# The batch boundary of a fused cross-attention: whose weights, queries, first keys and last contexts are made where

## The diff under test

In the last round of batch 0 TensorE now makes the next queries and first keys ahead of its last product with V, and the last context is transposed behind that product, into a scores bank instead of the key banks. ScalarE splits the next weights in step 3 and takes high queries and first high keys ahead of the last context. The loads of these weights are issued ahead of all of batch 1's contexts. In the first round of batch 1 the sum over the keys of the round before comes one step later, and the waits on the context are by step.

```diff
         def context_banks(n):
...
-            return [k_ps[c][:, :] if n >= LOADS else scores[n % 2][:, c, :] for c in range(DC)]
+            in_keys_banks = LOADS <= n < BATCH * LOADS - 1
+            return [k_ps[c][:, :] if in_keys_banks else scores[n % 2 if n < LOADS else 0][:, c, :] for c in range(DC)]
...
+        def has_next(b, i):
+            return stays_in_batch(i) or b < BATCH - 1
+
+        def next_pair(b, i):
+            return (b, i + 1) if stays_in_batch(i) else (b + 1, 0)
...
             for b in range(BATCH):
+                if b > 0:
+                    sp.wait_ge(w_low, b * PAIRS)
+                    sp.wait_ge(wq_copied, b * PAIRS)
+                    load_weights(0)
                 for n in range(b * LOADS, (b + 1) * LOADS):
...
-                    if n == SLOTS - 1:
+                    if n == SLOTS - 1 and b == 0:
                         load_weights(0)
...
-                    if not is_first(it):
+                    if not is_first(i):
                         load_weights(i)
...
             def body(it, b, i, parity):                      # ScalarE
-                if is_first(i):
-                    if b > 0:
-                        split_weights(it, b, i)
+                if is_first(it):
                     high_queries(it)
                 for j in range(STEPS + 1):
                     if j < STEPS:
                         keys = slice(j * CHUNK, (j + 1) * CHUNK)
-                        if j > 0 or is_first(i):
+                        if j > 0 or is_first(it):
                             high_keys(it, j)
                         stage_keys(it, j)
...
-                    if j == 3 and stays_in_batch(i):
-                        split_weights(it + 1, b, i + 1)
+                    if j == 3 and has_next(b, i):
+                        split_weights(it + 1, *next_pair(b, i))
                     if next_group(b, i, j) is not None:
                         context_high(act, next_group(b, i, j))
-                if stays_in_batch(i):
+                if has_next(b, i):
                     high_queries(it + 1)
                     high_keys(it + 1, 0)
                 if next_group(b, i, STEPS) is not None:
...
             def body(it, b, i, parity):                      # TensorE
-                if is_first(i):
+                if is_first(it):
                     project_q(it, b)
...
-                        pe.wait_ge(ctx_low, DC * (j + 1 if b == 0 else (b + 1) * LOADS))
-                    if j > 0 or is_first(i):
+                        pe.wait_ge(ctx_low, DC * (b * LOADS + j + 1))
+                    if j > 0 or is_first(it):
                         project_k(it, j)
-                    if j == (0 if is_first(i) else 1) and not is_first(it):
+                    if j == 1 and not is_first(it):
                         sum_over_keys(it - 1)
...
                             transpose_context(next_group(b, i, j))
+                    project_q(it + 1, b + 1)
+                    pe.wait_ge(w_low, it + 2)
+                    pe.wait_ge(ctx_low, DC * ((b + 2) * LOADS - 1))
+                    project_k(it + 1, 0)
                     product_with_v(it, b, i, parity, STEPS - 1)
+                    pe.wait_ge(exp_done, 2 * STEPS * (it + 1))
```

## The computation

```python
q = (query @ w_q).reshape(B, Q, HEADS, HEAD_DIM).transpose(0, 2, 1, 3)   # B=2, Q=256
k = (key @ w_k).reshape(B, Kl, HEADS, HEAD_DIM).transpose(0, 2, 1, 3)    # Kl=4096
v = (value @ w_v).reshape(B, Kl, HEADS, HEAD_DIM).transpose(0, 2, 1, 3)
scores = jnp.einsum('bhqd,bhkd->bhqk', q, k) * scale
attn = jax.nn.softmax(scores, axis=-1)
out = jnp.einsum('bhqk,bhkd->bhqd', attn, v)
out = out.transpose(0, 2, 1, 3).reshape(B, Q, HEADS * HEAD_DIM)
return out @ w_o
```

## Baseline

| | us |
|---|---|
| time, median of 3 | 1379.91 |
| the profiled execution, its own time | 1378.64 |
| its span in the trace | 1376.9 |
| TensorE (PE) busy in the span | 1269.1 (92%) |
| ScalarE (ACT) busy | 880.6 (64%) |
| VectorE (DVE) busy | 865.0 (63%) |
| GpSimd (POOL) busy | 411.5 (30%) |
| the boundary: last product with V of batch 0 begins on TensorE | 564.49 |
| the boundary: copy of the last context's high part on ScalarE, begin and length | 569.71, 1.09 |
| the boundary: first keys staged for GpSimd by ScalarE, begin and length | 577.93, 0.60 |
| the boundary: first scores of batch 1 begin on TensorE | 580.21 |

### Profiler output for the unedited kernel

One profiled execution on the slowest core, in us unless ns is written; L12 is line 12 of the kernel. 1 busy time (PEld: TensorE's weight loads), 2 busy tenths in 40 slices (PEclk: granted clock), 3 DMA queues, 4 the chain that ended last, 5 costly groups with the idle time before them and its releaser, 6 DMA issues. The chain is left out here.

```text
span 1376.9 us, 21414 instructions
## 1 busy us (share of the span) xinstructions
PE 1269.1 (92%) x8447; PEld 1007.5 (73%) x8447; DVE 865.0 (63%) x1121; ACT 880.6 (64%) x1543; POOL 411.5 (30%) x373
## 2 busy tenths in 40 slices
PE   4999999999999999899999999999999969898663
PEld 4887887878787878688878787878787834667422
DVE  4547575766666576655766667676657655657366
ACT  4858586867777776566868677777768512535242
POOL 4505051524334341240514233342515012030000
PEclk9999999999999999999999999999999979998876
DMA  5000000000000001200000000000000053353000
GB/s 171 1 1 20 1 20 1 20 1 20 8 13 16 1 20 47 77 20 1 20 1 20 1 21 20 1 20 1 16 1 4 1 198 59 41 65 37 1 0 16
DMA packets 29684, 34.62 MB, mean 25 GB/s; under 512 B 3985, under 2 KB 26001, under 8 KB 29329
## 3 DMA queue, kind: packets, MB, share of 16 engines
q1 hardware_dynamic: 27536, 29.83, 8.3%
q0 software_dynamic: 2048, 3.43, 1.8%
HBM read 25.89 MB, written 0.52 MB: 19 GB/s over the span
## 5 line engine op out<-in xcount | busy, mean ns | idle before, releaser
L496 DVE TENSOR_TENSOR prob_sum<-prob_sum,probs 128x1024 f32<-128x1024 f32 x224 | 261.6, 1221 | 171.1 <-ACT probs L417 170.4
L330 POOL TENSOR_TENSOR k_split<-probs,k_split 64x512 fp32r<-64x512 f32 x128 | 164.8, 1287 | 336.8 <-ACT probs L377 335.3
L473 DVE TENSOR_REDUCE step_max<-scores_a 128x2 f32<-128x1024 f32 x128 | 156.6, 1223 | 97.2 <-PE scores_a L599 97.1
L332 POOL TENSOR_TENSOR k_split<-probs,k_split 64x512 fp32r<-64x512 f32 x128 | 164.8, 1288 | 9.6
L417 ACT ACTIVATE probs<-scores_a 128x1024 f32<-128x1024 f32 x98 | 100.5, 1026 | 93.8 <-PE scores_a L612 93.8
L473 DVE TENSOR_REDUCE step_max<-scores_b 128x2 f32<-128x1024 f32 x128 | 155.6, 1216 | 0.0
L417 ACT ACTIVATE probs<-scores_b 128x1024 f32<-128x1024 f32 x98 | 100.6, 1027 | 56.0 <-PE scores_b L612 56.0
L322 POOL TENSOR_TENSOR w_lo<-w_raw,w_hi 128x768 fp32r<-128x768 f32 x16 | 38.1, 2379 | 326.7 <-ACT w_hi L344 326.7
L623 PE MATMUL out_ps<-probs,v_far 128*64 128x256 f32 x1024 | 118.0, 382 | 0.0
L623 PE MATMUL out_ps<-probs,v_near 128*64 128x256 f32 x1024 | 118.0, 382 | 0.0
L611 PE MATMUL scores_a<-q_twice,k_split 128*128 128x256 f32 x392 | 100.3, 288 | 0.2 <-ACT probs L417 0.2
(11 more groups left out here) (218 smaller groups left out, 2871.3 us busy)
## 6 DMA issues: line engine op xcount, KB each, us to landing
ctx_rows<-in_ctx_dram SPq DMA_DIRECT2D x10, 512.0 KB, 3.8
w_raw<-in_L_xattn_w_v_dram SPq DMA_DIRECT2D x14, 256.0 KB, 3.2
probs<-in_ctx_dram SPq DMA_DIRECT2D x6, 512.0 KB, 6.2
grouped<-dots_sb SPq DMA_DIRECT2D x16, 136.0 KB
grouped<-dots_sb POOLq DMA_DIRECT2D x16, 136.0 KB, 13.2
w_raw<-in_L_xattn_w_q_dram SPq DMA_DIRECT2D x16, 128.0 KB, 2.4
w_raw<-in_L_xattn_w_k_dram SPq DMA_DIRECT2D x16, 128.0 KB, 2.4
wo_pair<-in_L_xattn_w_o_dram SPq DMA_DIRECT2D x16, 128.0 KB, 2.1
```

Of the source, the lines that this page charges most:

```text
L330: pool.tensor_tensor(k_split[DH:P, A, keys], staged[0:DH], k_split[0:DH, A, keys].bitcast(F32), ALU.subtract).then_inc(k_low, 1)
L332: pool.tensor_tensor(k_split[0:DH, B, keys], staged[DH:P], k_split[DH:P, B, keys].bitcast(F32), ALU.subtract).then_inc(k_low, 1)
L473: dve.tensor_reduce(step_max[:, :, 1 - h, j - 1], scores[h][:, :, :], X, ALU.max).then_inc(max_done, 1)
L496: dve.tensor_tensor(prob_sum[:, h, :], prob_sum[:, h, :], probs[:, j % 2, h, :], ALU.add).then_inc(sum_done, 1)
```

## On the chip

Run time stayed within half a per cent, down by 0.38%.

| | before | after |
|---|---|---|
| time, median, us | 1381.13 (7 runs, 1377.32 to 1382.04) | 1374.69 (7 runs, 1373.69 to 1376.65) |
| ratio to before | | 0.9962 (95% interval 0.9951 to 0.9973) |
| span of the trace, us | 1376.9 | 1371.9 |

The ratio makes 5.2 us (0.0038 x 1381), with 3.7 to 6.8 us in its interval. The single runs of a kernel scatter by 3 to 5 us, so the boundary is better read in the traces.

A forecast was written before the change was run, and what follows sets the result against it. TensorE was taken to bound the cross-attention rounds, starved at the one batch boundary. From 566.6 the chain's terms put GpSimd's start at about 572.8 instead of 578.66, a 5.8 us gain, giving 1374.2 us (range 1371.8 to 1377.2).

The forecast's parts named there:

- Idle time and a clock that falls in it bound the boundary: At the batch boundary TensorE idles 2.15 and 2.35 us, and its clock falls to 0.86, then 0.54 of full speed.
- A chain from the low part of the last but one context over key projection, last product, transposes, a copy and the staging to GpSimd, of 6.2 us: At the boundary, from 566.6: 1.5, 1.85 to 1.95, 1.09, 1.1 and 0.6 us, so GpSimd begins at about 572.8.
- The gain at GpSimd: GpSimd begins on batch 1's first keys at about 572.8 instead of 578.66, a gain of 5.8 us.
- The 2.35 us idle was a wait for weights whose load stood behind the last context: At the boundary TensorE idles 2.35 us for weights loaded behind that context; the change moves their load some 60 us ahead.
- The split fits into step 3 at no cost: The weight split, about 1.2 us of ScalarE, leaves the boundary path for a place where ScalarE and GpSimd have room.
- The wait for the low part may lower the clock and undo the gain: At the boundary a 1.4 us wait slows work up to 573, some 5.8 us more, ending at 1380 us; slower 0.03.
- The last context's load no longer counts: At the boundary the last context lands by 568.59 even before the change, ahead of its new place at about 570.
- VectorE, which now divides just before the first largest scores, may give 0.2 us back: Behind the boundary, VectorE's division just before the first maxima may cost 0.2 us of the gain.
- Nothing behind that absorbs it: Behind the boundary the rounds are serial, so the 5.8 us gain is kept.

## Looking back

### Why the prediction was right, and where one of its steps was not

**The main cause.** The change makes the boundary between the batches 5.7 us shorter on TensorE, the engine that paces the kernel: from its last but one product of batch 0 to its first scores of batch 1 it takes 13.08 and 13.05 us in two traces, against 18.79 before. 3.26 us of this are idle time (2.15 and 2.35 us gone, 1.24 us new), and the other 2.45 us are the same matmuls at full clock that ran in part at half. By parts of the change, the early loads alone bring 0.52 us of the 5.71 (and that trace has 1.41 us more of idle just ahead), the split of the weights moved off the boundary 3.24 more, and the new order of queries, keys, last product and last context the last 1.95. Five kernels line up, one trace each:

| kernel | stretch | idle in it | busy | clock 560 to 580 |
|---|---|---|---|---|
| before | 18.79 | 4.50 | 14.29 | 0.83 |
| early loads alone | 18.27 | 4.52 | 13.75 | 0.91 |
| early loads and early split | 15.03 | 3.04 | 11.99 | 1.00 |
| the whole change | 13.08 | 1.24 | 11.84 | 1.00 |
| the whole change, last product ahead of the first keys | 11.83 | 0 | 11.83 | 1.00 |

Where the clock was full, the busy part is 11.8 to 12.0 us whatever the order; it is longer only in the two kernels in which the clock fell, and those are the two with 4.5 us of idle. The Trainium skill (TensorE: Matmul & The Clock Gate, What's actually happening) says that a gate sets this clock, at 1.2 or 2.4 GHz, by how busy TensorE has been recently; the table agrees. That the idle time brought the fall is read from these five orders; no run set the clock by itself. The mean granted clock of all executions fits: over the whole launch it is 0.9664 in 25 executions of the kernel before and 0.9681 in 13 of the changed kernel, from both series. Span times the share missing to full clock is 46.3 us and 43.8, so 2.5 us less (an estimate, with a standard error of 0.6), near the 2.45 us of the traces, though it takes in the other places where the clock falls too.

**The prediction of 1374.2 us** (0.4% faster, 1371.8 to 1377.2) against 1374.69 measured, ratio 0.9962 (0.9951 to 0.9973). Point by point:

- *Idle time and a clock that falls in it bound the boundary.* Right, as above.
- *A chain from the low part of the last but one context over key projection, last product, transposes, a copy and the staging to GpSimd, of 6.2 us.* Right, and 0.2 us short: the low part was done at 565.10 (563.81 and 1.29), GpSimd began at 571.53, 6.43 us later. The gain at GpSimd was put at 5.8 us and is 5.83, counted from the last but one product; that it is so close is in part luck, as the low part came 0.12 us sooner behind that product (4.98 against 5.10 us). That the chain is tight shows with the last product put ahead of the first keys: the wait of 1.24 us is filled and the first scores come 1.25 us sooner.
- *The 2.35 us idle was a wait for weights whose load stood behind the last context.* This step was wrong: it was a wait for ScalarE, which had the last context to copy before it could split. With the loads alone moved 60 us ahead, TensorE still waited 2.35 us and the kernel took 1378.09 us against 1378.88, ratio 0.9989. In the kernel before, ScalarE copied the last context until 570.80 and split the weights right behind it, while the last of their loads (issued at 565.95, 4.1 us to land) was down by about 570.05:

```profile
570.82 0.84 ACT L344 ACTIVATE w_hi<-w_raw 128x768 fp32r<-128x768 f32 x1
```

```profile
w_raw<-in_L_xattn_w_v_dram SPq DMA_DIRECT2D x1, 256.0 KB, 4.1
```

  That the sum came out all the same is luck: the change moves the split too. With loads and split moved, the stretch fell to 15.03 us.
- *The split fits into step 3 at no cost.* Right: in the changed kernel ScalarE does it from 541.07 to 542.22, and its next context copy still waits 1.00 us for TensorE:

```profile
541.07 0.84 ACT L355 ACTIVATE w_hi<-w_raw 128x768 fp32r<-128x768 f32 x1
...
543.22 1.09 ACT L230 ACTIVATE ctxT_hi<-k_both 128x512 fp32r<-128x512 f32 x2 [1.00 <-PE k_both L546]
```

- *The wait for the low part may lower the clock and undo the gain.* It did not: 1.00 over 560 to 580 in both traces of the changed kernel.
- *The last context's load no longer counts.* Right: its transposes start at 568.69 with no wait.
- *VectorE, which now divides just before the first largest scores, may give 0.2 us back.* It did not: its first search for them begins 0.75 us behind the first scores (573.95), before 0.74 (580.95).
- *Nothing behind absorbs the gain.* Right for the rest of the cross-attention, though one pair of traces does not show it. From the first scores of batch 1 to the last search for the largest scores on scores_a it took 486.42 to 486.67 us in five of the six traces, the second of the changed kernel among them, and 488.02 in its first, in which the clock was at 0.89 over 580 to 595. What follows took 310.0 to 311.8 us, with no order by kernel. This scatter, and one of up to 1.7 us ahead of the boundary, blurs the measured gain: 5.2 us (3.7 to 6.8) in the first series, and 4.4 us (2.8 to 5.9) with the changed kernel timed again (1374.72 us against 1378.88).
- *1374.2 us.* That this lies within 0.5 us of the measured time is partly luck: it is reckoned from 1379.91, and the kernel before had a median of 1381.13 over seven runs and 1378.88 over 25 in the other series. The ratio is the better match, 0.9959 forecast against 0.9962.

### What to carry to other kernels

A wait named after a tensor is not yet a wait for its load: look at what the engine that prepares it was doing until then, and whether the data had landed. Price idle time of TensorE with the work behind it as well: here matmuls at half clock cost 2.45 us beside 4.50 us of idle. Put ready work where an engine would wait: with the last product made ahead of the first keys, the last wait of 1.24 us went as well. And cut a boundary from a trace at the same two instructions on both sides, as whole spans add scatter of up to 2 us from other places.

### What was not expected of the hardware

Two idles of 2.15 and 2.35 us, with 1.09 us of transposes between them, went with a clock of 0.54 over 572 to 577; idles of 1.80 and 1.24 us with 1.96 us of matmuls between them, with the split moved, did not (1.00 over 560 to 580). The same kernel can differ from trace to trace: 0.89 and 0.77 over 30 to 45, 0.89 and 1.00 over 580 to 595, in two traces of the changed kernel.
